# Pair products of a feature-interaction tower: placing by 0/1 products on TensorE in place of transposes on VectorE, with a new order within a step

## The diff under test

- `select_pairs` is new: a matmul with a 128x32 matrix of zeros and ones picks, for one quarter of the samples and one column of `z_raw`, the rows that belong into a 32-row part of a chunk. 34 kinds and one row of sums for 4 quarters are 140 products a round; they replace the VectorE function `turn_z` (32x32 transposes and packing copies) and `turn_pairs`. The matrices come in a transfer of 128 x 34 x 4 x 32 numbers. ScalarE writes `z_raw` with the samples innermost.
- Pair products come four steps behind the turn instead of five; the second norm of a group is done within one step instead of two. The interaction layer of a round begins 13 steps behind its first turn instead of 15, after the step's pair products.
- The programs are unrolled, with no loop; round 2 uses the ordinary top layers, only round 3 the separate ones. One product with 512 columns makes the sums of the dense rows.

```diff
-W_LAG = 3
-Z_LAG = 5
-
-COPY_Z = Z_LAG + GROUPS
-TURN_Z = COPY_Z + 1
-LAYER = COPY_Z + 2, COPY_Z + 3
-NORM = COPY_Z + 4
-TOP1 = COPY_Z + 5, COPY_Z + 6
-TOP2 = COPY_Z + 7
-TOP2_OUT = COPY_Z + 8
+MIX = 3
+PAIR = MIX + 1
+STEPS = ROUNDS * GROUPS
+SELECT = PAIR + GROUPS
+LAYER = SELECT + 1, SELECT + 2
+STATS = SELECT + 3
+TURN_L = SELECT + 4
+TOP1 = SELECT + 5
+TOP2 = SELECT + 6
+RELU2 = SELECT + 7
+LAST = ROUNDS - 1
...
+def pair_blocks(c):
+    return [(c, 0)] + [(GROUPS - c, QUARTERS * (GROUPS - c))] * (CHUNKS <= GROUPS - c < GROUPS)
+def kinds():
+    out = []
+    for c in range(CHUNKS):
+        for block, shift in pair_blocks(c):
+            for jj in range(QUARTERS):
+                j = QUARTERS * block + jj
+                down = shift + jj if shift else 0
+                out.append((c, jj, 1 + j, [(i, i - down) for i in range(j, P)]))
+    out.append((CHUNKS - 1, 0, 0, [(i, i) for i in range(P // 2)]))
+    out.append((CHUNKS - 1, 1, 0, [(i, i - P // 2) for i in range(P // 2, P)]))
+    return out
+KINDS = kinds()
...
             sp.wait_ge(gathered[4], 16 * len(group_tiles(4)))
+            sp.dma_start(select[:, :, :, :], selects).then_inc(select_in, 16)
+            sp.dma_start(select_x[:, :], selects_x).then_inc(select_in, 16)
+            sp.wait_ge(gathered[6], 16 * len(group_tiles(6)))
             sp.dma_start(w_top1[:, :, :], w1).then_inc(w1_in, 16)
-            sp.wait_ge(gathered[6], 16 * len(group_tiles(6)))
             sp.dma_start(w_top2[:, :, :], w2).then_inc(w2_in, 16)
...
-                for i, c in enumerate(chunks):
-                    mm = nc.tensor.transpose(ps_p[:, BT * i:BT * (i + 1)], z_pack[:, 128 * c:128 * (c + 1)], identity[:, :])
+            def select_pairs(r, chunks, bank):
                 if chunks[0] == 0:
+                    pe.wait_ge(select_in, 32)
+                    pe.wait_ge(z_copied, len(Z_COPIES) * (r + 1))
+                for q in range(QUARTERS):
+                    for kind, (c, jj, col, _) in enumerate(KINDS):
+                        if c not in chunks:
+                            continue
+                        at = BT * (c - chunks[0]) + ZB * q
+                        first = all(k[:2] != (c, jj) for k in KINDS[:kind])
+                        last = all(k[:2] != (c, jj) for k in KINDS[kind + 1:])
+                        mm = nc.tensor.matmul(bank[P * jj:P * (jj + 1), at:at + ZB], select[:, kind, q, :], z_raw[:, col, :],
+                                              start=first, stop=last, skip_group_check=True)
+                    if chunks[-1] == CHUNKS - 1:
+                        at = BT * (CHUNKS - 1 - chunks[0]) + ZB * q
+                        b0 = BT * r + ZB * q
+                        mm = nc.tensor.matmul(bank[2 * P:3 * P, at:at + ZB], select_x[:, :], x_sum[:, b0:b0 + ZB],
+                                              start=False, stop=True, skip_group_check=True)
                 mm.then_inc(z_turned, 1)
...
+            def step(s):
+                if live(s - 1):
+                    project(s - 1)
+                if live(s - MIX):
+                    mix_features(s - MIX)
+                if live(s):
+                    turn_gathers(s)
+                if s == PAIR + STEPS - 1:
+                    late_top1(DENSE_K, (0, 1))
+                if live(s - PAIR):
+                    pairs(s - PAIR)
+                if due(s, SELECT):
+                    wait(pe, h2_ready, round_at(s, SELECT))
+                    pe.wait_ge(u_scaled, s)
+                    select_pairs(round_at(s, SELECT), (0, 1, 2, 3), ps_p[:, :])
+                    select_pairs(round_at(s, SELECT), (4,), ps_u[:, (s + 1) % 2, 1, 2, :])
+                if due(s, LAYER[0]):
+                    pe.wait_ge(zt_copied, 2 * round_at(s, LAYER[0]) + 2)
+                    interaction_layer(round_at(s, LAYER[0]), (0, 1, 2), ps_p[:, :])
+                if due(s, LAYER[1]):
+                    interaction_layer(round_at(s, LAYER[1]), (3, 4), ps_p[:, :])
+                if due(s, TURN_L):
+                    turn_layer(round_at(s, TURN_L), ps_p[:, :])
+                if due(s, TOP1):
+                    top1(round_at(s, TOP1))
+                if due(s, TOP2):
+                    top2(round_at(s, TOP2))
...
+            for s in range(STEPS + PAIR):
+                step(s)
+            pe.wait_ge(h2_ready, LAST)
+            pe.wait_ge(y_shifted, STEPS)
+            select_pairs(LAST, (0, 1), ps_p[:, :])
+            select_pairs(LAST, (2, 3), y_flat(0))
+            select_pairs(LAST, (4,), y_flat(1))
+            for c in range(CHUNKS):
+                pe.wait_ge(zt_copied, 2 * LAST + c // 2 + 1)
+                interaction_layer(LAST, (c,), ps_z[:, :])
+            late_top1(DENSE_K, (2, 3))
+            turn_layer(LAST, y_flat(0))
+            output(0, BT * LAST)
+            late_top1(LAYER_K)
+            late_top2()
+            pe.wait_ge(late_h2_ready, 1)
+            pe.wait_ge(out_copied, 1)
+            output(BT * LAST, B)
...
 # ScalarE, a step
+                if due(s, SELECT + 1):
+                    r = round_at(s, SELECT + 1)
+                    copy_selected(r, 0, slice(0, 4), ps_p[:, :])
+                    copy_selected(r, 1, slice(4, 5), ps_u[:, s % 2, 1, 2, :])
+                if due(s, TOP2):
+                    relu1(round_at(s, TOP2))
+                if due(s, RELU2):
+                    relu2(round_at(s, RELU2))
+                if live(s - 1):
+                    square_u(s - 1)
+                    root_u(s - 1)
+                if due(s, STATS):
+                    root_l(round_at(s, STATS))
+                if live(s - MIX):
+                    square_y(s - MIX)
+                if live(s):
+                    copy_gathers(s)
+                if s % GROUPS == PAIR - 1 and live(s):
+                    place_x(s // GROUPS)
+                if live(s - PAIR) and (s - PAIR) % BANKS + 1 in (stop for _, stop in Z_COPIES):
+                    copy_z(s - PAIR)
+                if due(s, TURN_L):
+                    scale_l(round_at(s, TURN_L), ps_p[:, :])
+                if live(s - MIX):
+                    root_y(s - MIX)
...
 # VectorE, a step
+                if due(s, STATS):
+                    stats_l(round_at(s, STATS), ps_p[:, :])
+                if live(s - MIX):
+                    shift_y(s - MIX)
+                if live(s - 1):
+                    invert_u(s - 1)
+                    scale_u(s - 1)
+                if live(s - MIX):
+                    sum_y(s - MIX)
+                if due(s, STATS):
+                    scale_l(round_at(s, STATS), ps_p[:, :])
...
+                if live(s - MIX):
+                    invert_y(s - MIX)
+                    scale_y(s - MIX)
```

More of the change, by code:

```diff
@@ L200, in dlrm_tower, with live, round_at, due @@
             sem(n) for n in ("h1_mm", "h1_ready", "h2_mm", "h2_ready", "out_mm", "out_copied", "stored"))
[L202 to L212, removed]
         def wait(eng, s, n):
-            if not isinstance(n, int) or n > 0:
+            if n > 0:
                 eng.wait_ge(s, n)
[L219 to L240, removed]
+        def live(g):
+            return 0 <= g < STEPS
+        def round_at(s, lag):
+            r = (s - lag) // GROUPS
+            return r if (s - lag) % GROUPS == 0 and 0 <= r < LAST else None
+        def due(s, lag):
+            return round_at(s, lag) is not None
         def z_copy_of(m):
@@ L249, in z_cols, with h1_bank, y_flat @@
             return slice(at, at + P + 1)
[L251 to L264, removed]
+        def h1_bank(c):
+            return ps_u[:, c // 2, c % 2, 0, :]
+        def y_flat(c):
+            return ps_y[c][:, :, :].rearrange("p a b -> p (a b)")
         LAYER_K, DENSE_K = tuple(range(USED // 128)), tuple(range(USED // 128, TOPK))
[L267 to L272, removed]
         block = ctx.enter_context(nc.Block())
@@ L327, in project_dense @@
                                               start=(k == 0), stop=(k == DD // 128 - 1))
-                if rounds[-1] == ROUNDS - 1:
+                if rounds[-1] == LAST:
                     mm.then_inc(x_mm, 1)
@@ L345, in sum_dense @@
                 pe.wait_ge(x_ready, 1)
[L346 to L350, removed]
+                pe.wait_ge(filled, 2)
+                nc.tensor.matmul(ps_p[0:1, :], rows[:, 0, 0:1], x_t[:, :], start=True, stop=True).then_inc(sx_mm, 1)
             def weights_of_sums(chunks):
@@ L360, in weights_of_sums, with place_sums @@
                                      stop=(c == CHUNKS - 1)).then_inc(sum_mm, 1)
-            def place_sums(c):
+            def place_sums():
                 pe.wait_ge(wl_sum_ready, 1)
                 pe.wait_ge(slot_in, 16)
[L366 to L374, removed]
+                nc.tensor.matmul(ps_p[:, :], slot[:, :], wl_sum[:, :], start=True, stop=True).then_inc(placed_mm, 1)
@@ L375, in turn_gathers @@
+            def turn_gathers(g):
+                r, q = divmod(g, GROUPS)
```

(222 more changed lines are left out.)

376 lines of the change are left out of this document (71 added, 305 removed).

## What the kernel has to compute

```python
x = layer_norm(dense_t @ Wd.T, gd, bd)                          # 128 per sample
y = layer_norm(jnp.einsum('bnd,ed->bne', sparse_t, Ws), gs, bs) # 26 x 128
y = jnp.einsum('bne,pn->bep', y, Wsi)                           # mix 26 features to 32
y = layer_norm(y, gsi, bsi)
T = jnp.concatenate([x[:, None, :], swapaxes(y, 1, 2)], axis=1) # 33 rows of 128
Z = jnp.einsum('bnd,bmd->bnm', T, T)
Zflat = Z[:, TRIL_I, TRIL_J]                                    # 528 pairs
z = layer_norm(Zflat @ Wl.T, gl, bl)                            # 512, 384 of them used
h = concatenate([z * mask, dense], axis=1)
h = maximum(h @ W_top1 + b_top1, 0.0)                           # 512
h = maximum(h @ W_top2 + b_top2, 0.0)                           # 256
return h @ W_top3
```

## Where the time went without the edit

| | before |
|---|---|
| time, median of 3 (range) | 181.74 us (181.1 to 182.51) |
| profiled execution: its own time, its span | 183.37 us, 181.6 us |
| TensorE busy / weight loads | 156.6 us (86%) / 120.1 us |
| VectorE busy | 118.1 us (65%) |
| ScalarE busy | 98.0 us (54%) |
| GpSimd busy (gathers) | 101.0 us (56%), over before 137 us |
| mean granted TensorE clock | 0.972 of full speed |

### Profiler output for the unedited kernel

The page is one execution under the profiler, slowest core; times in us unless marked ns, Lnnn a source line. Parts: engine busy times, 40 slices in busy tenths (PEclk is TensorE's granted clock), DMA queues, the critical chain, the costliest instruction groups (busy, mean ns, idle before and its releaser), DMA issues.

```text
span 181.6 us, 5111 instructions
## 1 busy us (share of the span) xinstructions
PE 156.6 (86%) x1888; PEld 120.1 (66%) x1888; DVE 118.1 (65%) x300; ACT 98.0 (54%) x413; POOL 101.0 (56%) x108
## 2 busy tenths in 40 slices
PE   0288979799796887999999989999998999789894
PEld 0275865468584665656899864779986658585573
DVE  2818645588796599249874996696499669860300
ACT  3005634568674648157947675486677643623052
POOL 1777777777777777777777777777770000000000
PEclk9999999999997897599999999999999999999999
DMA  3531716341111111111111111111010000000000
GB/s 95 187 86 30 289 52 219 125 144 27 31 28 26 32 24 29 25 31 30 24 33 25 31 29 25 29 22 28 23 29 7 0 0 5 0 0 4 0 0 0
DMA packets 5295, 8.27 MB, mean 46 GB/s; under 512 B 2400, under 2 KB 3100, under 8 KB 5021
## 3 DMA queue, kind: packets, MB, share of 16 engines
q0 software_dynamic: 3328, 3.41, 8.2%
q1 hardware_dynamic: 1949, 4.62, 7.6%
HBM read 8.03 MB, written 0.00 MB: 44 GB/s over the span
## 4 chain that ended last, share of the span: by engine, by line
PE 36%; POOL 23%; DVE 16%; issue 14%; ACT 7%; DMA 2%; DVEq 0%; ACTq 0%; SPq 0%
POOL emb L313 23%; PE ps_p L432 11%; PE ps_y L397 7%; PE ps_p L450 5%; DVE z L897 4%; PE ps_u L386 3%; DVE y_var L879 3%; ACT u_sq L628 2%; DVE y L872 2%; PE ps_z L410 2%; PE ps_u L476 2%; PE ps_y L492 1%; DVE rows L889 1%; DMA emb<-tbl,idx 1%; DMA idx_base<-base 1%
## 5 line engine op out<-in xcount | busy, mean ns | idle before, releaser
L313 POOL DMA_INDIRECT emb<-tbl,idx x104 | 100.8, 969 | 35.0 <-issue 31.4
L397 PE MATMUL ps_y<-wsi,u_norm 128*128 128x192 f32 (+4 forms) x256 | 47.3, 332 | 0.0
L397 PEld LDWEIGHTS ps_y<-wsi,u_norm 128*128 128x128 f32 x256 | 41.9, 206 | 5.2 <-issue 2.1
L872 DVE SCALAR_TENSOR_TENSOR y<-ps_y,vec,shift 128x512 f32<-128x512 f32 x32 | 23.9, 746 | 22.0 <-PE ps_y L397 22.0
L628 ACT ACTIVATE u_sq<-ps_u 128x128 f32<-128x128 f32 x104 | 27.3, 279 | 11.8 <-PE ps_u L386 11.7
L621 ACT COPY emb_t<-ps_u 128x256 f32<-128x256 f32 (+1 forms) x32 | 10.5, 328 | 32.8 <-PE ps_u L376 32.7
L642 ACT ACTIVATE y_sq<-y 128x512 f32<-128x512 f32 x32 | 20.0, 624 | 9.1 <-DVE y L872 9.1
L386 PE MATMUL ps_u<-ws_c,emb_t 64*128 64x128 f32 x208 | 23.8, 337 | 0.9 <-ACT emb_t L621 0.5
L386 PEld LDWEIGHTS ps_u<-ws_c,emb_t 64*128 64x128 f32 x208 | 17.1, 214 | 9.6 <-issue 5.6
L879 DVE TENSOR_REDUCE y_var<-y_sq 128x16 f32<-128x512 f32 x32 | 21.7, 678 | 0.8 <-ACT y_sq L642 0.8
L432 PE MATMUL ps_p<-wl,z_t 128*128 128x512 f32 x40 | 21.7, 656 | 0.4 <-ACT z_t L675 0.4
(11 more groups left out here) (87 smaller groups left out, 168.3 us busy)
## 6 DMA issues: line engine op xcount, KB each, us to landing
emb<-tbl,idx POOLq DMA_INDIRECT x104, 2.4
wl<-wl_chunks SPq DMA_DIRECT2D x1, 1280.0 KB, 5.4
w_top<-w SPq DMA_DIRECT2D x1, 1280.0 KB, 5.7
dense<-dense_t SPq DMA_DIRECT2D x1, 512.0 KB, 3.8
w_top<-w SPq DMA_DIRECT2D x1, 512.0 KB
pick<-picks SPq DMA_DIRECT2D x1, 255.0 KB, 2.8
wsi_raw<-wsi_rows SPq DMA_DIRECT2D x1, 208.0 KB, 2.5
wd<-wd_t SPq DMA_DIRECT2D x1, 128.0 KB, 2.7
```

Of the source, the lines that this page charges most:

```text
L313: pool.indirect_dma_start(emb[:, k, :], None, tbl, bass.IndirectOffsetOnAxis(ap=idx[:, g:g + 1], axis=0),).then_inc(gathered[q], 16)
L397: mm = nc.tensor.matmul(flat[:, lo:hi], u_norm[:, tile, :], wsi[:, tt, b0:b1, :], start=(n == 0), stop=(n == len(parts) - 1), skip_group_c ...
L872: nc.vector.scalar_tensor_tensor(y[:, m % 2, :, :], ps_y[m % 2][:, :, :], col("gs"), shift[:, :].unsqueeze(1).broadcast_to([128, BANK_B, P ...
```

## Forecast, written ahead of the run

The prediction took TensorE to bound the kernel, without slack in the middle rounds: 181.7 + 7.4 (two rounds of 3.7 us) - 2 (the end) = 187 us, 80% range 180 to 192.

## Measured

Run time went up by 22.1%.

| | before | after |
|---|---|---|
| time, median of 4 | 181.91 us (181.1 to 182.51) | 222.71 us (220.22 to 222.89) |
| ratio | | 1.221, 95% interval 1.212 to 1.231 |
| profiled execution: time, span | 183.37 us, 181.6 us | 222.89 us, 221.1 us |
| TensorE busy, matmuls | 156.6 us, 1888 | 173.3 us, 2980 |
| VectorE / ScalarE busy | 118.1 / 98.0 us | 115.4 / 101.2 us |

The account below looks back on a forecast made before the run.

Parts of the forecast that it names:

- that 140 products take 3.4 us: Each round on TensorE: 140 added small products priced like the pair products, 16 in 0.39 us, so 3.4 us.
- the round of which the prediction thought that it could absorb some of the work: Round 1: fewer layers of the round before run beside its mixing, so TensorE can absorb some added work; no size given.
- The wait for the scaling of the newest group: Each round: the added products wait for the newest group's scaling, estimated at 1 us a round.
- may save little: At the end: one step less of lag saves little, as a whole round 2 top layer stands before the last mixing.
- next to no slack: Middle rounds: TensorE works without a gap, 33.5 us a round, so it has no slack to take more work.
- the 3.7 that the prediction had added: Middle rounds: 2.7 us net for products plus 1 us of wait; two rounds without slack give 7.4 us.
- their removal helped nothing: Middle rounds: about 3.3 us of transposes and copies a round leave VectorE, of which TensorE hardly felt anything.
- The end, where 2 us were to come back: At the end: with copies hidden, products need 3.4 us in place of a 5.4 us path, so 2 us back.
- the 5.4 us of the transposes' path: At the end before the change: from the 32x32 transpose (159.60) to the layer (164.98), 5.4 us.

## Afterwards

### Why the prediction was wrong

**The way was right, the size not.** Slower was forecast, at 187 us (180 to 192); measured were 222.71 us against 181.91. The forecast of +5 us was an eighth of the measured +41.

**The main cause is the number of TensorE instructions, not their columns.** The 140 small 0/1 products of a round are 560 instructions, two loads and two matmuls each. With 35 products of 128 columns in their place, the same columns with a quarter of the instructions, one run of the changed kernel took 195.68 us, 27.0 us of the 41 less (these 35 products pick wrong pairs, so this is a measurement and not a remedy). With 140 products of 128 columns, four times the columns with the same instructions (and wrong pairs again), one run took 223.86 us, 1.2 us more.

Call the time from the end of a round's pair products to the next projection, or at the end to the interaction layer, a stretch of products. With the 35 products the four stretches were 20.5 us shorter in sum. About half of that, 10.0 us, are six idle pieces of 1.1 to 2.7 us inside the changed kernel's stretches, in which TensorE waited for instructions: each began about when 16 KB were being fetched and ended 1.25 to 1.57 us after they had landed, and between two such pieces TensorE ran exactly 256 instructions. With 140 longer products all of this idle time but one piece of 0.52 us was gone. The other half is busy time: the many small products took longer to run than the few long ones. The remaining 6.5 us came back outside the stretches.

The Trainium skill's page "Runtime: NRT & Kernel Launch" (section "Instruction fetch mechanics") says that instructions arrive in blocks of 16 KiB while earlier ones run, and that the crossing of a block is mostly hidden. The trace agrees on the size (23 pieces, 0.38 MB), and on the hiding in the kernel before: with its loop written out it fetched 15 pieces instead of 11 and took the same time (ratio 0.9992). Through 140 short products it does not agree: TensorE stood idle for 1.1 to 2.7 us at a piece.

**The step that failed: that 140 products take 3.4 us.** The prediction priced them at the rate of the pair products, 0.39 us for 16, which was read from a burst of 16. It put the arrival of the instructions at nothing. Where the instructions were there, the products were no slower than that rate: 65 of them took 1.30 us, 20 ns each. Over a whole stretch they were not there. One run of 107 products took 3.30 us (31 ns each; why these are slower is open), the last 28 of a stretch, with the two-row products of the sums among them, 1.7 us, and then come the waits for instructions. The four stretches, with the wait ahead of their first product, took 7.3, 7.8, 9.7 and 9.5 us instead of 4.4. The first of these is in the round of which the prediction thought that it could absorb some of the work. The wait for the scaling of the newest group, estimated at 1 us, measured 1.04 to 1.09 us. The page "TensorE: Matmul & The Clock Gate" of the Trainium skill (section "Wait — 56ns, not 53.3ns?") gives a floor of about 25 ns between starts however short a matmul is; the traces here show 20 to 31 ns a product (two matmuls) for 32 columns in four column parts, so that floor, counted by matmuls, does not hold for these.

**The clock was not in the sum.** In the changed kernel the granted clock stayed at 1.00 (2.4 GHz) from 60 to 114 us, through the first stretch and its idle piece of 1.13 us. Inside each of the three others, behind an idle piece or in one, it fell to 0.50 (1.2 GHz); from 160 us to the end it is 0.84 to 0.85 on average. Behind the second stretch a turn, the pair products and six matmuls of the layer took 4.71 us, and behind the third a projection and a mixing took 3.38 us; in the kernel with 35 products, at 1.00, the same took 3.36 and 1.85 us. The last interaction layer took 6.33 us, and 4.56 us in the kernel with 140 longer products, whose mean clock is 0.992 against 0.907. In that kernel the four stretches are 9.2 us longer in sum (10.8, 10.8, 10.8 and 11.1 us) and the span only 1.0 us longer, so outside the stretches about 8 us came back. Most of that can be put down to the clock; it was not measured by itself.

**The new order was taken for neutral, and costs about 10 us.** The prediction said of the shorter lag (pair products four steps behind the turn instead of five) only that it "may save little". It did not follow ScalarE's order. ScalarE now squares the mixed rows, which waits for VectorE and so for this step's mixing, ahead of copying the turned gathers, and the next projection waits for that copy:

The timeline of ScalarE in the changed kernel, some steps ahead of the first products:

```profile
50.16 0.63 ACT L606 ACTIVATE y_sq<-y 128x512 f32<-128x512 f32 x1 [1.45 <-DVE y L817]
50.70 0.35 ACT L586 COPY emb_t<-ps_u 128x256 f32<-128x256 f32 x1
```

And TensorE's next projection there:

```profile
51.11 0.72 PE L371 MATMUL ps_u<-ws_c,emb_t 64*128 64x128 f32 x8 [1.12 <-ACT emb_t L586]
```

A step with no other TensorE work loses 1.15 us to this loop; in all it is 12.3 us in 13 steps. With the order and the lag of before, and the 140 products, one run took 212.60 us, 10.1 us less; with the 35 products as well the kernel took 189.28 us (runs from 188.0 to 191.48), 6.4 us less than with those alone. The edit moved the copy and the lag together, so which of the two gives how much is open.

**What was right, and what is luck.** TensorE bounded the middle rounds and had next to no slack (its timeline before has one gap of some 0.55 us a round), so that products put on it made every round longer. With the order and the lag of before and 35 products, the products' wait included, a round takes 35.7 us against 33.5: the 2.2 us more compare with the 3.7 that the prediction had added, 2.7 for 140 products and 1 for the wait. No run has the transposes of VectorE gone and no products in their place, so that their removal helped nothing is argued and not shown. That this kernel, at 189.28 us, lies near the forecast of 187 us is in part luck: it has a quarter of the products, and not the lag that was priced. The end, where 2 us were to come back, lost time instead: from the first product (193.91) to the layer (202.75) it took 8.8 us against the 5.4 us of the transposes' path.

### What to carry to other kernels

Price many small matmuls by their instructions as well as by their columns: a rate read from a burst of 16 does not hold for 140, once instruction pieces are used up faster than they arrive. Look first for fewer and longer products: the same columns in a quarter of the instructions took 27.0 us off, though how to place the pairs rightly with so few is open here. Four times the columns in the same number of instructions left the whole time about as it was, though the stretches themselves grew by 9.2 us. When the order within a step is changed, follow each engine's program for an operation that waits for this step's work ahead of one that the next step needs.

### What the runs showed of the hardware

- TensorE's instructions came in pieces of 16 KB, 256 instructions each (128 matmuls and 128 loads ran between two idle pieces). In the products the starts of such pieces lay 3.5 to 4.0 us apart (155.2, 158.7 and 162.1 us in the third stretch), so 64 products of 32 columns, 1.3 us of work at 20 ns, could not run at their own pace, while 64 products of 128 columns at 55 ns (3.5 us) could.
- Writing out the loop of the kernel before cost nothing that can be measured (ratio 0.9992, interval 0.9961 to 1.0022).
- With longer products in the same number of instructions, and so with only one idle piece, the granted clock was 1.00 in every window from 60 us on, and 0.992 on average against 0.907. With the short ones it fell to 0.50 inside three of four stretches, and what came after them was slower too.
